# One more tile buffer, one more kept tile, and a store counted as two steps, in a streamed normalise-and-gate kernel

### What is the reference?

```python
def _gn(v, G=32, eps=1e-5):                 # group norm over 4 channels and all pixels of a batch
    g = v.reshape(B_, G, C_ // G, H_, W_)
    m = jnp.mean(g, axis=(2, 3, 4), keepdims=True)
    s = jnp.var(g, axis=(2, 3, 4), keepdims=True)
    return ((g - m) / jnp.sqrt(s + eps)).reshape(v.shape)

def _L0_conv_ref(x, W, b):
    u = jnp.mean(x, axis=1, keepdims=True)              # over the channels of one pixel
    s = jnp.sqrt(jnp.var(x, axis=1, keepdims=True, ddof=1))
    n_x = (x - u) / (s + 1e-06)
    n_x = jnp.einsum('bchw,oc->bohw', n_x, W) + b[None, :, None, None]
    return x * n_x

x = x + _L0_conv_ref(_gn(x), W, b)
```

### Which lines change?

There are 50 buffers instead of 49 and 34 kept tiles instead of 33. A store is planned to take two steps instead of one, and the planned spacing of loads is 0.64 of a step instead of 0.62. To make room in SBUF, the 0/1 matrix behind the channel sums is stored once and read through a sliding window (the same values), `miss` takes the memory of `root` (which adds a wait on ScalarE), small columns share one tensor, and the scratch space for DMA descriptors is 256 instead of 1024.

```diff
-BUFFERS = 49
-KEPT = 33
+BUFFERS = 50
+KEPT = 34
...
-STORE_STEPS = 1
+STORE_STEPS = 2
 DROP_STEPS = 2
-LOAD_GAP = 0.62
+LOAD_GAP = 0.64
...
-CONST_COLS = {"group_avg": P, "sum_rows": ROWS * 32, "rows_bc": 1, "rows_c": 1, "norm_eps": 1}
+CONST_COLS = {"group_avg": P, "sum_rows": ROWS + 32, "rows_bc": 1, "rows_c": 1, "norm_eps": 1}
...
-        "sum_rows": np.tile(np.arange(32)[None] % ROWS == np.arange(ROWS)[:, None], (P, 1, 1)).reshape(P, -1),
+        "sum_rows": np.tile(np.arange(ROWS + 32) % ROWS == 0, (P, 1)),
...
-        bias_sb = sb("bias_sb", [P, 1])
-        w_sum = sb("w_sum", [P, 1])
+        columns_sb = sb("columns_sb", [P, 8])
+        bias_sb, w_sum, gate_shift, out_shift = (columns_sb[:, i:i + 1] for i in range(4))
+        norm_scalars = columns_sb[:, 4:6]
...
-        norm_scalars = sb("norm_scalars", [P, 2])
-        gate_shift = sb("gate_shift", [P, 1])
-        out_shift = sb("out_shift", [P, 1])
...
-        miss = sb("miss", [P, CHUNK])
+        miss = root
...
                         nc.scalar.add(approx[:, :], root[:, :], at["norm_eps"]).then_inc(root_eps_done, 1)
+                        act.wait_ge(root_eps_done, done)
                         nc.scalar.activation(miss[:, :], root[:, :], ACT.Square).then_inc(root_sq_done, 1)
...
-                        rows = at["sum_rows"][:, 32 * k:32 * k + 32]
+                        rows = at["sum_rows"][:, ROWS - k:ROWS - k + 32]
...
-    nc = bacc.Bacc("TRN2", target_bir_lowering=False, num_devices=1, dynamic_dma_scratch_size=1024)
+    nc = bacc.Bacc("TRN2", target_bir_lowering=False, num_devices=1, dynamic_dma_scratch_size=256)
```

### What does the profiler show before the change?

How to read it: one execution, slowest core, us unless ns; L and a number is a source line. 1 busy time by engine, 2 the same in 40 slices (tenths; PEclk the granted TensorE clock), 3 DMA queues, 4 the chain that set the end, 5 groups by cost and what they waited for, 6 DMA issues and landing times.

```text
span 1921.1 us, 67613 instructions
## 1 busy us (share of the span) xinstructions
PE 1709.8 (89%) x28706; PEld 924.4 (48%) x28706; DVE 1727.3 (90%) x2120; ACT 1434.4 (75%) x2498; POOL 1458.6 (76%) x1684
## 2 busy tenths in 40 slices
PE   0079998999889998999989999899999999899998
PEld 0045554555445554555545555455545555455553
DVE  5669998999899998999989998999989999888887
ACT  5588885888768986888859888588877888544442
POOL 0067877888778887888878887788878888688885
PEclk9989999999999999999999999999999999999999
DMA  9979998999989998999989999899999999845675
GB/s 378 404 292 347 381 387 304 393 391 394 330 322 416 381 399 332 343 400 379 394 312 383 387 392 376 286 408 388 388 348 330 411 376 388 309 188 198 252 276 221
DMA packets 184188, 671.63 MB, mean 350 GB/s; under 512 B 20688, under 2 KB 21072, under 8 KB 183888
## 3 DMA queue, kind: packets, MB, share of 16 engines
q1 hardware_dynamic: 110160, 398.85, 56.1%
q10 hardware_dynamic: 73728, 268.47, 35.0%
HBM read 398.80 MB, written 268.44 MB: 347 GB/s over the span
## 4 chain that ended last, share of the span: by engine, by line
PE 60%; DVE 18%; DMA 10%; issue 6%; POOL 3%; SPq 2%; ACT 2%; POOLq 0%; ACTq 0%; DVEq 0%
PE proj_ps L732 35%; PE sums_ps L720 13%; PE factor_ps L706 11%; DMA tiles<-x 6%; DVE scaled L630 5%; DVE bn L674 4%; DVE bn L675 4%; DMA out<-tiles 4%; SPq L412 2%; DVE tiles L643 2%; POOL tiles L445 1%; POOL tiles L456 1%; DVE gn L584 1%; ACT squares L528 1%; ACT unused L513 0%
## 5 line engine op out<-in xcount | busy, mean ns | idle before, releaser
L732 PE MATMUL proj_ps<-scaled,w_t 128*32 128x512 f32 x8192 | 993.6, 603 | 0.1
L456 POOL TENSOR_SCALAR tiles<-tiles,out_shift 128x1024 f32<-128x1024 f32 x512 | 577.5, 1128 | 241.7 <-DVE tiles L643 239.0
L643 DVE SCALAR_TENSOR_TENSOR tiles<-proj_ps,gate_shift,tiles 128x1024 f32<-128x1024 f32 x512 | 643.8, 1257 | 72.1 <-PE proj_ps L732 70.6
L445 POOL TENSOR_SCALAR tiles<-tiles,norm_scalars 128x1024 f32<-128x1024 f32 x512 | 618.9, 1209 | 58.7 <-DMA tiles<-x 57.7
L513 ACT ACTIVATE unused<-tiles,bn 128x1024 uint8<-128x1024 f32 x560 | 635.0, 1134 | 0.9 <-DMA tiles<-x 0.9
L630 DVE TENSOR_TENSOR scaled<-tiles,factor_ps 128x1024 f32<-128x1024 f32 x512 | 619.3, 1210 | 8.7 <-PE factor_ps L706 3.9
L528 ACT ACTIVATE squares<-tiles 128x1024 f32<-128x1024 f32 x512 | 538.1, 1051 | 112.0 <-POOL tiles L445 66.3
L706 PE MATMUL factor_ps<-pieces,pick_sb 128*128 128x128 bf16 x4096 | 318.1, 221 | 100.8 <-DVE scaled L630 84.6
L720 PEld LDWEIGHTS sums_ps<-tiles,const_sb 128*32 128x32 f32 x8192 | 247.7, 111 | 318.5 <-issue 277.4
L732 PEld LDWEIGHTS proj_ps<-scaled,w_t 128*32 128x32 f32 x8192 | 214.6, 109 | 363.3 <-issue 309.3
L706 PEld LDWEIGHTS factor_ps<-pieces,pick_sb 128*128 128x128 bf16 x4096 | 231.9, 98 | 210.8 <-DVE scaled L630 103.4
(11 more groups left out here) (56 smaller groups left out, 727.4 us busy)
## 6 DMA issues: line engine op xcount, KB each, us to landing
tiles<-x SPq DMA_DIRECT2D x760, 512.0 KB, 10.0
out<-tiles ACTq DMA_DIRECT2D x512, 512.0 KB, 7.0
const_sb<-const SPq DMA_DIRECT2D x1, 193.5 KB, 2.4
scaled<-w SPq DMA_DIRECT2D x1, 64.0 KB, 2.1
scaled<-ident SPq DMA_DIRECT2D x1, 64.0 KB, 2.2
pick_sb<-pick SPq DMA_DIRECT2D x1, 8.0 KB, 2.2
bias_sb<-bias SPq DMA_DIRECT2D x1, 0.5 KB, 2.2
```

The source lines that it names most:

```text
L445: nc.gpsimd.tensor_scalar(place(s), place(s), norm_scalars[:, 0:1], norm_scalars[:, 1:2], ALU.add, ALU.mult).then_inc(normed, 1)
L456: nc.gpsimd.tensor_scalar(place(s), place(s), 1.0, out_shift[:, 0:1], ALU.mult, ALU.add).then_inc(finished, 1)
L643: nc.vector.scalar_tensor_tensor(out=place(s), in0=proj_ps[:, s % 2, :], scalar=gate_shift[:, 0:1], in1=place(s), op0=ALU.add, op1=ALU.mul ...
L732: mm = nc.tensor.matmul(proj_ps[q:q + 32, s % 2, h:h + BANK], w_t[:, q:q + 32], scaled[:, s % 2, h:h + BANK], start=True, stop=True)
```

### How fast was the old version?

| what | before |
|---|---|
| median of three runs | 1923.73 us (1922.91 to 1929.28) |
| profiled execution, its time | 1922.92 us |
| profiled execution, its span | 1921.1 us |
| TensorE busy | 1709.8 us (89%) |
| VectorE busy | 1727.3 us (90%) |
| ScalarE busy | 1434.4 us (75%) |
| GpSimd busy | 1458.6 us (76%) |
| read and written in HBM | 398.80 MB and 268.44 MB |
| queue of the loads, queue of the stores | 56.1% and 35.0% of 16 DMA engines |

### What was expected?

Where the change acts, the prediction took the kernel as bound by transfers and, almost equally, by TensorE. It summed 1923.7 - 9.6 - 7 to about 1907 us, range 1888 to 1926 us, with a chance of 0.69 for faster.

### What happened to the run time?

Faster: a run takes 1.7% less time than it did.

| what | before | after |
|---|---|---|
| median | 1922.91 us (1922.17 to 1929.28, 5 runs) | 1890.81 us (1889.98 to 1894.8, 5 runs) |
| ratio, 95% interval | | 0.9832 (0.9817 to 0.9848) |
| span of the profiled execution | 1921.1 us | 1888.8 us |

The kernel became 32.1 us faster (1922.91 - 1890.81), about twice the forecast of 16.7 us, and its time lies just above the lower bound of the range. From the page of the kernel after: the two rows that answer to the earlier trace rows.

A forecast was written before the change was run, and what follows sets the result against it.

The forecast's parts named there:

- the term of 7 us for the load queue: At seven batch boundaries, moving tenants off buffers whose store is late was credited about 1 us each, 7 us in all.
- the slow stretch: The window around a batch boundary, 856 matmuls in 60 us, said to lose 8 us against its neighbour.
- the term of 9.6 us for seven saved loads of 1.37 us each: One load fewer a batch, seven of the eight in transfer-bound periods between boundaries, was to save 9.6 us.
- the side costs: The added ScalarE wait, once in four tiles, and the narrower constants were said to hide, costing nothing.
- The strongest way to the other side: Statistics tiles' loads queue later; seven boundaries each lose 2 us more than the saved load returns, about 1937 us; slower: 0.13.

### Why was the prediction right in direction and wrong in size?

**The main cause.** The gain comes from planning the store as two steps, and that works only by giving loads other buffers. Put alone into the kernel before, it took 0.9807 of the time (medians 1891.33 and 1927.62 us). With the store alone counted as one step again in the changed kernel, the time was 1927.17 us, a ratio of 0.9997. Loads are issued in order, each behind a wait until its buffer's last store has landed (7.0 us). In the kernel before, ahead of each batch boundary, the load of tile 53 (of 0 to 63 in a batch) stood about one step (3.4 us) behind such a store and held the queue for 9.8 to 12.0 us; the last streamed tiles followed the same way. GpSimd, which starts the work on a tile, waited 57.7 us for loads, 52.5 us of it for six tiles from 53 on (53, 54, 56, 57, 58 and 61); after the change 11.7 us were left. From 60 to 20 us ahead of each boundary TensorE got through 606 to 623 matmuls, 672 to 676 after the change. Exchanging the buffers of tiles 53 and 54 alone, with two statistics tiles behind them, gave 0.9923; rotating the buffers of tiles 57 to 62 alone gave 0.9936. The two were not run together, and the half per cent that their sum lacks against the two-step store isn't assigned to a load.

**The step that failed first: the term of 7 us for the load queue.** The prediction saw the right mechanism, a load held up by the store in front of it, but not the loads that do the harm. Its example, a wait of 12.8 us, ended more than 93 us ahead of the boundary, where GpSimd waited for no load; the harmful one, in front of tile 53, was 12.0 us. It then took only an eighth of the loss of the slow stretch, about 1 us at each of seven boundaries, without a row behind that fraction. With the store alone changed, the kernel was 1927.62 - 1891.33 = 36.3 us faster, some 5 us a boundary. The trace of the kernel before had rows to size it by: GpSimd waited 57.7 us for loads in all, and 9.1 us of it, in five waits, from 60 to 20 us ahead of the second boundary.

**The step that failed second: the term of 9.6 us for seven saved loads of 1.37 us each.** It read a DMA share of 1.00 as transfers setting the pace. They don't in the middle of a batch: in 160 us TensorE ran 2620 matmuls in the kernel of 760 loads and 2618 in that of 752. VectorE, busy 154 of those 160 us, and TensorE, busy 153.9, wait there only for each other, 4.8 us and 6.0 us in 151 us, and neither they nor GpSimd wait for a load. No gain from one transfer fewer is seen there. With the two-step store alone, 95 loads a batch took a ratio of 0.9807 (0.9783 to 0.9832); with one kept tile and one buffer more and the spacing of 0.64 as well, 0.9832 (0.9817 to 0.9848). The saved load bought nothing that can be seen. Keeping 34 tiles alone did give 0.9918, but that plan also moves tile 53 away from its store by one step; how much of it belongs to the traffic stays open. That the measured time still fell inside the forecast range is partly luck: one term was about five times too small, and the other, too large, made up for some of it.

**The step that held: the side costs hide.** The prediction had the wait added on ScalarE and the narrower constants cost nothing. The new layout with the old plan took 0.9996 (0.9984 to 1.0009).

**The strongest way to the other side** in the prediction was that the longer planned store and the extra kept tile would make the statistics loads late at each boundary, with about 1937 us. It didn't come. The stretch around the second boundary got faster: 928 matmuls in 60 us where 856 ran.

**What the prediction left out: the spacing of loads.** It doesn't name the step from 0.62 to 0.64. With 0.62 put back in the changed kernel, the time was 1906.7 us (ratio 0.9898, against 0.9832). Exchanging tiles 53 and 54 in that kernel brought it to 1894.74 us (0.9837). So, as far as these runs show, the spacing works by accident: at 0.64 the planner happens to give tile 53 a buffer long free.

### What carries over to other kernels?

In a queue that issues loads in order, size the trouble by what the consumer waits for, tile by tile, not by the queue's own waits: their sum was 1270 us before and 1226 us after a 32 us gain, and a gap of 11.6 us in front of one tile cost nothing where a gap of 12.0 us in front of another did. What decides, by these runs, is whether the time from the older store's issue to the consumer's step (four steps of 3.4 us for tile 53) covers the store's landing and the load's (7.0 + 10.0 us). When a planner assigns buffers, count a tenant as staying until its store has landed (here two steps, not one), and where constants of the plan act erratically, look for the one load behind the youngest store, and move that load alone to see. Here a DMA share of 1.00 said that transfers were in flight, not that they set the pace; compare the rate of the compute engines with and without the transfer.

### What did the runs show of the hardware?

The 16 DMA engines stayed 0.96 busy (359 GB/s) in the 40 us in which the load queue stood for 12.0 and 8.1 us: the loads' queue still took 55.5% of the engines' time over these 40 us and the stores' own queue 39.5%. The standing queue was therefore hard to see in the DMA share; it was plain in the times at which loads were issued.

Late loads also cost clock. In the kernel before, TensorE stood idle for 2.62 us up to 522.47 us, and the granted clock was 0.61 and 0.53 of full speed in the next two stretches of 2 us (523 to 527 us), that is mostly at its lower level, 1.2 GHz in place of 2.4; sixteen matmuls of 128x512 took 3.25 us there and 1.92 us right after. In the last 20 us ahead of a boundary the clock was 0.91 at five of the seven boundaries before and at one of the seven after. A clock of 0.91 over 20 us is worth 1.8 us at full speed, so four such dips fewer come to about 7 of the 32 us, an estimate. With the two-step store alone it fell at three of the seven boundaries, and the whole gain was there all the same. No run prices the clock apart from the idle time that it stands behind.

The three settings of the plan don't add. The two-step store brought 1.9% in the plan with 49 buffers and 33 kept tiles, about half a per cent (0.9951 to 0.9898) with 50 and 34 at a spacing of 0.62, and 1.65% (0.9997 to 0.9832) with 50 and 34 at 0.64.
